# Fourth layer's cross attention rebuilt in columns, its state part spread over other steps; third layer's value products moved between steps

### Which function is being tuned?

```python
# third layer, twice: over the tokens, then over the context
q = xn @ wq
k, v = jnp.split(cn @ wkv, 2, axis=-1)                  # 16 heads of 64
attn = jax.nn.softmax((q @ k.T + rel_pos_bias) * SCALE, axis=-1)
out = (attn @ v) @ wo + bo

# fourth layer: state part
zxbcdt = _rms(x, norm_w) @ in_proj_w
z = zxbcdt[..., :D_INNER]
xBC = zxbcdt[..., D_INNER:D_INNER + CONV_DIM]
dt = jax.nn.softplus(zxbcdt[..., -H_M:] + dt_bias)
conv = conv_b + sum((padded[:, k:k + L, :] * conv_w[:, k] for k in range(D_CONV)))
xBC = jax.nn.silu(conv)
...
y = ys.transpose(1, 0, 2, 3) + D_skip[None, None, :, None] * xh
u = _rms(y.reshape(b, L, D_INNER) * jax.nn.silu(z), gnorm_w)
h = resid + u @ out_proj_w

# fourth layer: cross attention, 8 heads of 32
q, k, v = _ln(h) @ Wq, enc @ Wk, enc @ Wv
scores = jnp.where(pad_mask, -1e9, q @ k.T / np.sqrt(dh))
ctx = jax.nn.softmax(scores, axis=-1) @ v
return h + ctx @ Wo
```

### Which lines change?

In the third layer the four value products of a turn (`v00` to `v11`) move from the ending of the turn before into the first four steps of the turn, and the query product waits for the first of two token copies of ScalarE instead of for both. In the fourth layer the cross attention is rebuilt with the classes `Part` and `Columns`, which the other layers use already. The values (125x32) are now the loaded weights and the turned probabilities stream, four heads side by side in one PSUM bank (`sides=4`), so that the output comes out turned. The row sums come from the exponential's accumulator, and VectorE scales the probabilities of each head by their reciprocal before they are turned. The lags are three and four steps instead of two and three, with four buffers of probabilities and eight of turned ones. The state part's jobs stand at other steps; one convolution tap moves to ScalarE and the product with dt to GpSimd; the norm of x is computed within the turn before; the output product of the first sequence stands at step 14.

```diff
         def own_values_ready(k):
             j, r = own_at(k)
-            return [P.got_before(f"v{j}{r // 2}")] if r % 2 == 0 else []
+            return [P.got(f"v{j}{r // 2}")] if r % 2 == 0 else []
...
             beside_own[2 + t] = [(f"ck0{t}", "dve")]
+        for s in range(4):
+            beside_own[s] = [(f"v{s // 2}{s % 2}", "act")] + beside_own.get(s, [])
         chain = [("cv010", "act"), ("y1", "dve"), ("cv020", "act"), ("cv001", "act"), ("yT", "act"), ("cv011", "act"), ("cv021", "act"), ("cT10", "act"), ("cT11", "act")] \
...
-        ending = [("k0", "act"), ("z1", "dve")] + [(f"k{t}", "act") for t in (1, 2, 3)] + [(f"v{j}{half}", "act") for j in range(PAIR) for half in range(2)]
+        ending = [("k0", "act"), ("z1", "dve")] + [(f"k{t}", "act") for t in (1, 2, 3)]
...
-            def values(i):
-                for j in range(PAIR):
-                    for half in range(2):
-                        name, a = f"v{j}{half}", 1024 + 512 * half
-                        for sem, count in P.free(i, name):
-                            pe.wait_ge(sem, count)
-                        product(pe, P.bank(name)[:T, 0:512], [(xcT[:, kt, j * T:(j + 1) * T], V["skv"][:, kt, a:a + 512]) for kt in range(KT)]).then_inc(P.full.sem, 1)
+            def values(i, j, half):
+                name, a = f"v{j}{half}", 1024 + 512 * half
+                for sem, count in P.free(i, name):
+                    pe.wait_ge(sem, count)
+                product(pe, P.bank(name)[:T, 0:512], [(xcT[:, kt, j * T:(j + 1) * T], V["skv"][:, kt, a:a + 512]) for kt in range(KT)]).then_inc(P.full.sem, 1)
             def own_side(i, s):
+                if s < 4:
+                    values(i, s // 2, s % 2)
                 if 2 <= s <= 7:
...
-                for out, g, b in outs:
+                for n, (out, g, b) in enumerate(outs):
                     for t in range(KT):
                         last = act.activation(out[:, t, :], P.bank(name)[:, t * TP:(t + 1) * TP], ACT.Identity,
                                               scale=c.column[g][:, t:t + 1], bias=c.column[b][:, t:t + 1])
+                    if n + 1 < len(outs):
+                        last.then_inc(x_ready.sem, 1)
                 last.then_inc(P.emptier(name).sem, 1)
...
-        cv = sb("cv", CP, PAIR, CT, H3, DH3 + 1)
+        cv = sb("cv", CP, PAIR, CT, D)
...
+        LAG_VALUES = 4
+        def cross_at(k):
+            return k // H3, k % H3
         def cross_ready(k):
-            return [P.got_before(n) for n in ("cq", f"ck{PAIR - 1}{KT - 1}", f"cv{PAIR - 1}1")] if k == 0 else []
-        cross = Phase("c", False, H3, DH3, lambda j, hh: qz[:, hh // 4, hh % 4, j * T:(j + 1) * T], lambda j, hh: ckT[:, j, hh // 4, :],
-                      lambda j, hh, t: cv[:, j, t, hh, :], cross_ready, bias=lambda hh: padded[:T, :])
-        LAST = cross.items + LAG_V
-        state_jobs = {2: [("xT", "act")], 3: [("b0", "act"), ("b1", "act")], 4: [("b2", "act"), ("dt", "dve")], 5: [("z0", "dve")], 6: [("z1", "dve")],
-                      9: [("ck00", "dve"), ("ck01", "dve")], 11: [("xh0", "act"), ("xh1", "act"), ("g", "act")], 12: [("dc00", "dve"), ("dc01", "dve")], 13: [("dc10", "dve"), ("dc11", "dve")],
-                      15: [("ys0", "dve"), ("ys1", "dve")], 16: [("ck10", "dve"), ("ck11", "dve")],
-                      17: [("cv00", "act"), ("cv01", "act"), ("uT0", "act"), ("uT1", "act")], 18: [("h0", "dve"), ("h1", "dve"), ("cv10", "act"), ("cv11", "act")],
-                      LAST: [("yT", "act"), ("cq", "act")]}
-        of_state = [name for s in range(LAST + 1) for name, _ in state_jobs.get(s, [])]
-        ends = [("cOT", "act"), ("o0", "dve"), ("o1", "dve")]
-        P = Ring(ctx, nc, "l3_product", banks[5:8], [job for s in range(LAST + 1) for job in state_jobs.get(s, [])] + ends)
+            j, hh = cross_at(k)
+            return ([P.got_before("cq")] if k == 0 else []) + ([P.got_before(f"ck{j}{KT - 1}")] if hh == 0 else [])
+        def cross_values_ready(k):
+            j, hh = cross_at(k)
+            return [P.got_before(f"cv{j}1")] if hh == 3 else []
+        def cross_q(k, g):
+            j, hh = cross_at(k)
+            return qz[:, hh // 4, hh % 4, j * T:(j + 1) * T]
+        def cross_value(k, g, t):
+            j, hh = cross_at(k)
+            return cv[:, j, t, hh * DH3:(hh + 1) * DH3]
+        cross = Part("c", PAIR * H3, DH3, T, cross_q, lambda k, g: ckT[:, cross_at(k)[0], cross_at(k)[1] // 4, :], cross_value, cross_ready, cross_values_ready,
+                     lambda k: (f"cO{cross_at(k)[0]}", cross_at(k)[1] // 4 * T), lambda k: OT_of[:, cross_at(k)[0], :], bias=lambda k: padded[:T, :],
+                     sides=4, emptied_by="act")
+        LAST = cross.items + LAG_VALUES
+        state_jobs = {-1: [("xT", "act")], 0: [("b0", "act"), ("b1", "act")], 1: [("b2", "act"), ("dt", "dve")], 2: [("z0", "dve")], 3: [("z1", "dve")],
+                      6: [("dc00", "dve"), ("dc01", "dve")], 8: [("dc10", "dve"), ("dc11", "dve")], 9: [("xh0", "act"), ("xh1", "act"), ("g", "act")],
+                      10: [("ck00", "dve"), ("ck01", "dve")], 12: [("ys0", "dve")], 13: [("ys1", "dve")], 14: [("cv00", "act")], 15: [("cv01", "act")],
+                      16: [("uT0", "act"), ("uT1", "act"), ("ck10", "dve")], 17: [("h0", "dve"), ("h1", "dve")], 18: [("ck11", "dve")],
+                      19: [("cv10", "act"), ("yT", "act")], LAST: [("cv11", "act"), ("cq", "act")]}
+        out_jobs = {14: [("o0", "dve")], LAST + 1: [("o1", "dve")]}
+        def names(s):
+            return [job for job, _ in state_jobs.get(s, [])]
+        P = Ring(ctx, nc, "l3_product", banks[5:8], [job for s in range(-1, LAST + 2) for job in out_jobs.get(s, []) + state_jobs.get(s, [])])
         O = Ring(ctx, nc, "l3_output", banks[4:5], cross.output_jobs())
-        A = Attention(ctx, nc, "l3", [cross], banks[0:2], banks[2:4], O)
+        A = Columns(ctx, nc, "l3", [cross], banks[0:2], banks[2:4], O, 3, LAG_VALUES, 4, 8)
         x_come, c_come, z_sent = c.x_come[3], signal("context_come", 16 * PAIR), signal("z_sent", 16)
-        measured, rooted, normed = signal("measured", 3), signal("rooted", 3), signal("normed", 3)
+        measured, rooted, normed = signal("measured", 2), signal("rooted", 2), signal("normed", 2)
+        x_measured, x_rooted, x_normed = signal("x_measured", 1), signal("x_rooted", 1), signal("x_normed", 1)
         gate_tanh = signal("gate_tanh", PAIR)
...
+            def root_x(i):
+                pool_x_steps.start(i)
+                pool.wait_ge(x_measured.sem, x_measured.count(i, 0))
+                inverse_roots(pool, pool_x_steps, T, PAIR, ms[:, 0, :], ve_x, rstd[:, 0, :], c.eps, c.halves, x_rooted)
+                pool_x_steps.end()
+            def state(i, k):
+                if k == 3:
+                    spread_decays(i, 0)
+                elif k == 5:
+                    spread_decays(i, 1)
+                elif k == 8:
+                    pool.wait_ge(P.emptier("xh1").sem, P.count_emptied(i, "xh1"))
+                    for j in range(PAIR):
+                        pool.tensor_tensor(of_heads(dtx[:, j, :]), of_heads(xs[:, j, :]), wide(dt[:, j, :], 2, HD), ALU.mult).then_inc(stepped.sem, 1)
+                elif k == 9:
+                    for j in range(PAIR):
+                        last = pool.tensor_tensor(of_heads(dxs[:, j, :]), of_heads(xs[:, j, :]), wide(row_D, 2, HD), ALU.mult)
+                    last.then_inc(skipped.sem, 1)
+                elif k == 11:
+                    root_x(i + 1)
+                elif k == 13:
+                    pool.wait_ge(measured.sem, measured.count(i, 0))
+                    inverse_roots(pool, pool_steps, T, PAIR, ms[:, 1, :], ve, rstd[:, 1, :], c.eps, c.halves, rooted)
+                elif k == 15:
+                    pool.wait_ge(measured.sem, measured.count(i, 1))
+                    inverse_roots(pool, pool_steps, T, PAIR, mv[:T, :, 1], ve, rstd[:, 2, :], c.eps, c.halves, rooted)
...
             def state(i, s):
-                if s == 2:
-                    turn_tokens(pe, c, P, i, "xT", xhat, normed.this(0))
-                elif s == 3:
+                if s == -1:
+                    turn_tokens(pe, c, P, i, "xT", xn, x_normed.this(0))
+                elif s == 0:
                     channels(i, 0, P.got("xT"))
                     channels(i, 1)
-                elif s == 4:
+                elif s == 1:
                     channels(i, 2)
                     time_steps(i)
-                elif s in (5, 6):
-                    gate_rows(i, s - 5)
+                elif s in (2, 3):
+                    gate_rows(i, s - 2)
+                elif s in (6, 8):
+                    decays_spread(i, (s - 6) // 2)
                 elif s == 9:
-                    context_keys(i, 0)
-                elif s == 11:
                     for j in range(PAIR):
                         inner_turned(i, j)
                     meetings(i)
```

(213 more changed lines are left out.)

239 lines of the change are left out of this document (119 added, 120 removed).

### What did one profiled run look like?

How to read it: one execution, slowest core, us unless ns; L and a number is a source line. 1 busy time by engine, 2 the same in 40 slices (tenths; PEclk the granted TensorE clock), 3 DMA queues, 4 the chain that set the end, 5 groups by cost and what they waited for, 6 DMA issues and landing times. The chain is left out here.

```text
span 3918.5 us, 67366 instructions
## 1 busy us (share of the span) xinstructions
PE 3655.7 (93%) x21780; PEld 2821.2 (72%) x21780; DVE 1993.2 (51%) x6063; ACT 1714.4 (44%) x4725; POOL 380.8 (10%) x471
## 2 busy tenths in 40 slices
PE   8999999999989999999979999999999997888888
PEld 7778887877768878888766666666666665666666
DVE  4645464455525665555544544544544545555554
ACT  3544454444533443334325554554554552333333
POOL 1101110110010111111000000000000001111110
PEclk9999999999989999999989999999999997899889
DMA  6000000000040000000010000000000000000000
GB/s 194 4 11 14 14 4 11 14 12 6 3 131 11 13 13 13 13 13 13 0 46 11 8 7 14 8 7 14 8 7 14 7 6 20 13 13 16 21 10 5
DMA packets 58221, 74.87 MB, mean 19 GB/s; under 512 B 6736, under 2 KB 55344, under 8 KB 56784
## 3 DMA queue, kind: packets, MB, share of 16 engines
q1 hardware_dynamic: 57936, 71.22, 5.9%
HBM read 63.81 MB, written 7.40 MB: 18 GB/s over the span
## 5 line engine op out<-in xcount | busy, mean ns | idle before, releaser
L161 PE MATMUL l_bank<-l_xT,weights_of_layers_and 128*128 128x224 f32 x2816 | 625.1, 376 | 27.8 <-ACT l_xT L2847 8.5
L161 PEld LDWEIGHTS l_bank<-l_xT,weights_of_layers_and 128*128 128x128 f32 x2816 | 553.1, 202 | 57.4 <-ACT l_xT L2847 10.1
L614 ACT ACTIVATE l_pT<-l_bank 125x336 f32<-125x336 f32 (+2 forms) x608 | 290.4, 478 | 287.1 <-PE l_bank L546 276.7
L546 PEld LDWEIGHTS l_bank<-identity,l_p 112*125 112x125 f32 (+2 forms) x1952 | 271.8, 173 | 145.8 <-issue 67.8
L546 PE MATMUL l_bank<-identity,l_p 112*125 112x112 f32 (+2 forms) x1952 | 320.4, 276 | 15.6 <-DVE l_p L593 10.5
L161 PE MATMUL l_bank<-l_cT,weights_of_layers_and 128*128 128x375 f32 x832 | 316.7, 511 | 4.7 <-DVE l_z L1811 3.7
L335 PE MATMUL l_bank<-l_cv,l_pT 125*112 125x17 f32 (+1 forms) x2304 | 267.8, 247 | 45.3 <-ACT l_pT L377 44.1
L313 PEld LDWEIGHTS l_bank<-identity,l_p 112*125 112x125 f32 (+1 forms) x1408 | 218.5, 184 | 112.3 <-ACT l_p L373 11.2
L335 PEld LDWEIGHTS l_bank<-l_cv,l_pT 125*112 125x112 f32 x2304 | 260.5, 180 | 52.5 <-DVE l_O L419 26.6
L161 PE MATMUL l_bank<-weights_of_layers_and,l_cT 128*125 128x256 f32 (+2 forms) x960 | 295.7, 448 | 0.1
L728 POOL TENSOR_TENSOR l_ve<-l_mv,eps 112x2 f32<-112x2 f32 (+1 forms) x89 | 17.3, 195 | 2576.9 <-DVE l_mv L722 2576.9
(11 more groups left out here) (252 smaller groups left out, 6224.4 us busy)
## 6 DMA issues: line engine op xcount, KB each, us to landing
l_cT<-in_ctx_turned SPq DMA_DIRECT2D x32, 375.0 KB, 3.4
l_cx<-in_ctx SPq DMA_DIRECT2D x16, 375.0 KB
context_rows<-in_ctx_reversed SPq DMA_DIRECT2D x16, 375.0 KB
x_after_layer<-l_z SPq DMA_DIRECT2D x24, 224.0 KB, 2.4
tokens<-x_after_layer SPq DMA_DIRECT2D x24, 224.0 KB, 2.6
weights_of_layers_and<-bias_lines_kept SPq DMA_DIRECT2D x1, 2625.0 KB, 16.8
weights_of_layers_and<-in_L_xattn_w_fused SPq DMA_DIRECT2D x1, 2048.0 KB, 10.8
weights_of_layers_and<-in_L_xattn_w_ff SPq DMA_DIRECT2D x1, 2048.0 KB, 12.7
```

The source lines that it names most:

```text
L161: last = pe.matmul(out, left, right, start=(k == 0), stop=(k == len(pairs) - 1))
L546: last = pe.transpose(TR.bank(m)[:ph.keys, g * ph.rows:(g + 1) * ph.rows], p[:ph.rows, m % self.p_slots, g * ph.keys:(g + 1) * ph.keys], i ...
L614: return act.activation(out, src, ACT.Copy)
```

### How fast was the old version?

| | |
|---|---|
| measured, three runs | 3917.63, 3962.56, 3963.89 us |
| profiled execution, own time | 3920.26 us |
| span of its records | 3918.5 us |
| busy: PE, DVE, ACT, POOL | 93%, 51%, 44%, 10% of the span |
| granted TensorE clock, mean | 0.958 |

### What did the forecast say?

TensorE was taken to bound the fourth layer; 15 us less in seven turns (107 us) and perhaps 12 in the last gave about 3840, or 3800 from lower times, put at 3828. Over 2% faster: 0.86; within 2%: 0.11; slower: 0.03.

### Faster or slower?

Faster: a run takes 2.9% less time than it did.

The changed kernel takes 3822.57 us (median of four runs, 3821.16 to 3828.89), the kernel before 3940.1 us (median of four, 3915.51 to 3963.89). The ratio is 0.9705 with a 95% interval of 0.9623 to 0.9787: faster. The two profiled executions of before and after have spans of 3918.5 and 3821.0 us, 97.5 us apart.

A forecast was written before the change was run, and what follows sets the result against it.

The forecast's parts named there:

- The forecast's terms: Fourth layer: seven turns of 15 us less give 107 us, the last turn perhaps 12 more.
- the starting point: Whole kernel: 3962.56 us become about 3840, from the lower measured times about 3800; put at 3828.
- Third layer, forecast nothing: Third layer: TensorE is busy 391.66 of 400 us, moving value products takes no work away, about nothing gained.
- A turn of the fourth layer, forecast 66 us and 15 less: Fourth layer's turn: 81.7 - 8.8 - 5 - 1.5 = about 66 us, 15 less.
- The idle term: Fourth layer's turn: TensorE's idle time falls from 12.8 to about 4 us.
- The longer lags: Fourth layer: scores-to-copy chain does not fit two steps; lags of three and four help cut idle from 12.8 to about 4 us.
- The wait that the forecast named: Fourth layer's values product: TensorE waits for ScalarE's copy of the turned probabilities, 1.80 us in one step.
- the 12 that were forecast: Fourth layer's last turn, without state part and hence all latency: perhaps 12 us less.
- VectorE "not the bound": Fourth layer's turn: with scalings added and other work given up, VectorE is busy some 47 of 66 us, still not the bound.
- The forecast's strongest way to end slower: Fourth layer: VectorE delays scalings, TensorE waits 1.5 us more at 16 steps, 24 us a turn, about 4040 us; slower: 0.03.
- TensorE's lighter work: Fourth layer's turn: values product from about 9 to 3 to 6 us, output's turning (0.95 us) gone, about 5 us less.
- 1.5 more from a higher clock: Fourth layer's turn: fewer gaps lift TensorE's clock a little, worth 1 to 2 us.

### Why was the prediction right in its number, partly by luck, and wrong in several of its steps?

The forecast was 3828 us; measured were 3822.57 us. The main cause of the outcome is the fourth layer with its rebuilt cross attention: from the third layer's last store to the end the kernel takes 78.65 us less, of the 97.5 us between the two spans. The third layer's part alone on the kernel before gave the other 18 us (3900.73 against 3918.27 us). TensorE's busy time in a turn of the fourth layer fell from 70.2 to 61.5 us and its idle time only from 12.5 to 11.1, and the groups of instructions have the values product at 11.8 us a turn before and 3.3 after. What the new attention is worth without the moved tap, the moved product with dt and the norm of x computed ahead was not run.

That the number came out so near is in part luck. The forecast's terms give 119 us less, all in the fourth layer, where 78.65 came; 18.85 came in the third layer, where it had nothing. The other 21 us lie in the starting point: taken from 3962.56 us the terms gave 3840, from the lowest of the times before 3800, and 3828 was put between them. The profiled execution of before is one of the lower ones (3920.26 us), and from it the terms give about 3801.

**Third layer, forecast nothing, gave 18 us.** The step was: TensorE is busy 391.66 of 400 us there, moving work takes none away. True for the work (143.4 us a turn before, 143.2 after), but the 2.1% of idle time is 3.1 us a turn, and 1.60 us of it stood at one place: TensorE had nothing to do until the first probabilities of the turn were scaled, while the value products stood in a block ahead. Spread between the first scores they fill it (a wait of 1.0 us for ScalarE's token copies fell to 0.2 as well), and the turn falls from 146.7 to 144.3 us, in each turn but the last.

**A turn of the fourth layer, forecast 66 us and 15 less, took 72.6 us and 10.2 less** (mean of five turns, 82.8 before). The idle term is the one that failed: forecast from 12.8 to about 4 us, measured from 12.5 to 11.1. The waits for ScalarE's copies of the turned probabilities and of the turned output and for the norm of x went, as forecast, 10.4 us in one turn of before; and new ones came, for VectorE's scaling, scans and SiLU product, for GpSimd's spread decays and for the copy of the queries, 9.4 us in one turn of after.

**The longer lags were named as the reason; of the turning's lag this is refuted, of the values product's it is open.** With the probabilities turned two steps after the scores instead of three, and multiplied with the values after four as in the changed kernel, a turn with state part takes 71.3 us, no more than the 72.6 with three. The wait that the forecast named stood at the values product, 6.2 us in a turn before, and no run put that product back to three steps. The turning's lag matters in the last turn, where no jobs of a coming turn stand between the steps: 53.5 us with two, 28.4 with three. (These are the distances of the last two stores of the output.) The kernel before took 33.9 there with two steps; its VectorE does not scale the probabilities between exponential and turning. So the last turn gained 5.5 us, not the 12 that were forecast.

**Nor does it matter where the state part's jobs stand.** Put back at their old steps, the kernel takes 3821.60 us, the same as 3822.57. The new places save TensorE 1.5 us of idle time a turn and give back 1.9 us in busy time, for the same matmuls at a granted clock of 0.91 instead of 0.94. That the two are linked is what the runs show together; how the places of the jobs set the clock is not settled.

**VectorE "not the bound" was true of the average only.** It is busy 47.4 of 72 us, as forecast (47 of 66). But of the stretch of steps 2 to 9, where the time steps, taps and scans stand, it is busy 17.3 us in the 18 in which most of TensorE's waits stand. Eight scalings a turn made thin in this stretch (8 of 375 columns, so that these heads stay unscaled) save 17.5 us of the layer; eight others made thin save 6.2. With the fourth convolution tap back on VectorE the kernel takes 3844.62 us, 22 more. Most of these differences are not idle time but TensorE's own busy time at another clock: the same 1780 matmuls of five turns take 295.0 us at 0.95 with the scaling thin and 307.4 at 0.91 as it is, and 322.2 at 0.86 in the profiled execution with the tap back (which took 3905.22 us, so that not all of its difference is the tap's). The forecast's strongest way to end slower was VectorE between exponential and turning, 24 us a turn; the two sets of thinned scalings give back 2.9 and 0.9 us a turn.

**TensorE's lighter work was right in kind and too small.** Forecast were 5 us and 1.5 more from a higher clock; TensorE's busy time fell by 8.8 us a turn, at a granted clock of 0.91 instead of 0.89. In the groups of instructions the old values product has 738 passes of together 90.6 us, and with 96 passes a turn that is 11.8 us; the new one has 456 passes of 15.8 us, 3.3 a turn. The forecast had 9 us for the old product, as it took each head's last pass to be overlapped, and 3 to 6 for the new one. Yet not all of that is time won. With 6.5 us of work put back into the product (heads one after another, and twice) the turn grew by 2.65 us only.

The Trainium skill, TensorEngine Tiling (Array Packing), in its section Performance Considerations, names this very rebuilding for a small streamed side: swap loaded and streamed operand and put four column tiles side by side. Its section Overview puts the factor at up to four. Here the whole rebuilding took the product from 11.8 to 3.3 us a turn, a factor of 3.6, and the overlap of the four heads alone from 1.43 to 0.78 us, a factor of 1.8.

The 10.2 us a turn can be divided only by estimate: the tap is worth 2.5 to 3.4 us by the run that put it back, and the product some 3.4 if 40% of its 8.5 us show as in the run with the doubled product, which measured the new turn and not the old one with its other waits. The remaining 3.4 to 4.3 us were not isolated, and with them what makes up for the scaling of every head, of which thinning gave back 3.8 us. In the trace of before a turn has a wait of 2.1 us for the copy of the turned output, the turning itself (0.95 us), and a wait of 2.1 us for the norm of x; all three are gone after, and a wait of 1.5 us for the queries has come. That these are the rest is argued from the rows, not shown.

### What carries over to other kernels?

Before work is called free to move because its engine is 98% busy, look where the last 2% stand: one gap of 1.6 us in each turn at the head of a softmax pipeline was worth filling. Judge a second engine by the stretch in which the first one waits for it, not by its share of the turn. And where a longer lag is meant to hide latency, count the other work between the steps first: with state jobs between them two steps to the turning were enough, without such jobs two steps cost 25 us more than three in one turn.

### What did the runs show of the hardware?

TensorE's clock can carry more of a difference than its waits do. Of the 2.9 us that thinner scaling saved a turn 2.5 were shorter busy time for the same matmuls, at a granted clock of 0.95 instead of 0.91. In the 9 us pieces of one turn the level goes from 1.00 to 0.62, 0.80 and 0.63: it falls where TensorE idles for 5.6 of 18 us, and is low as well in the piece behind, in which TensorE is busy for 8.67 of 9 us. The same block of 24 passes of the changed kernel shows what the level costs: it spans 0.78 us at a granted clock of 1.00, 1.24 at 0.62 (from 3380.98 us) and 1.30 at 0.59 (from 3527.62 us).

At a granted clock of 1.00, 24 passes of 32 loaded columns that stream 112 columns span 0.78 us (33 ns a pass) when four heads with their own 32 output partitions alternate, and 1.43 us (60 ns a pass) in head order. The gap is not a constant of the order: 48 such passes in head order span 2.31 us, 48 ns a pass.
